# Attention plus soft mixture of experts on eight cores: own epsilon on VectorE, logits ahead of qkv, two filler products, maxima spread by transposes, shared buffers and a new step order

### What does this kernel compute?

```python
xn = layernorm(x)                                    # x: (8, 512, 128)
# attention, 16 heads of 8
q, k, v = split(xn @ w_qkv.T); q = rms_norm(q); k = rms_norm(k)
y = softmax(q @ k.T * 8 ** -0.5) @ v
y = y - sum(y * v / |v|) * v / |v|
attn = y @ w_proj.T
# soft mixture of experts, 64 experts of 32 slots
logits = einsum("bmd,dnp->bmnp", xn, phi)
dispatch = softmax(logits, axis=0)                   # over the batch of 8
combine = softmax(logits.reshape(b, m, n * p), -1)
slots = einsum("bmd,bmnp->bnpd", xn, dispatch)
ffn = einsum("bnpd,bmnp->bmd", einsum("bnpd,nde->bnpe", slots, W) + b, combine)
out = x + attn + ffn
```

### What does the change do?

The lists get a new order, of which the start matters most:

```diff
-WARM_UP = 12
+WARM_UP, AFTER_FIRST = 14, 2
 PE:
-    xT0 qkv0 qkv1 qkv2 qkv3 L0 L1 L2 L3 L4 L5 xT1 L6 stackT0 L7 stackT1 xT2 D0 stackT2 D1 stackT3 A0 A1 xT3 D2 D3 A2
+    xT0 L0 qkv0 qkv1 qkv2 qkv3 L1 L2 L3 L4 L5 xT1 L6 L7 xT2 D0 stackT0 stackT1 D1 stackT2 D2 xT3 A0 A1 stackT3 D3 D4
 VectorE:
-    stats0 phi0 norm0 wq xT0 stats1 phi1 stats2 stats3 rmsA norm1 rmsB diff1 rmsC split0 norm2 xT1 diff2 split1 norm3
-    xT2 D0 diff3 stats4 stats5 D1 xT3 norm4 stats6 norm5 diff4 diff5 D2 xT4 stats7 norm6 diff6 xT5 D3 D4 norm7 D5
-    diff7 max1 xT6 D6 D7 xT7 D8 D9 max2 D10 max3 D11 D12 D13 D14 own D15 D16 low0 max4 max5 D17 D18 D19 Y0 low1 D20
+    stats0 phi0 norm0 wq xT0 stats1 phi1 stats2 stats3 rmsA norm1 rmsB diff1 norm2 rmsC diff2 xT1 split0 xT2 split1
+    norm3 diff3 stats4 D0 xT3 stats5 norm4 diff4 stats6 norm5 D1 diff5 xT4 D2 D3 norm6 stats7 xT5 diff6 D4 D5 D6 norm7
+    xT6 diff7 D7 xT7 D8 D9 D10 own D11 D12 max1 D13 max2 D14 D15 D16 D17 D18 D19 D20 max3 D21 D22 Y0 low0 D23 low1
```

The epsilon of the own tokens is added on VectorE, TensorE gets fillers, a logits step puts both low products last, and the row maxima go over all partitions by transposes of a broadcast column:

```diff
+            def warm(count):
+                for n in range(count):
+                    nc.tensor.matmul(ring[:, n % RING_SLOTS, 0, 0:P], ident[:], ident[:], start=True, stop=True)
...
                 last.then_inc(bank_filled, 1)
+                if n == 0:
+                    warm(AFTER_FIRST)
...
-                for n in range(2):
-                    s = slice((2 * u + n) * P, (2 * u + n + 1) * P)
+                pieces = [slice((2 * u + n) * P, (2 * u + n + 1) * P) for n in range(2)]
+                for n, s in enumerate(pieces):
                     nc.tensor.matmul(dst[:, n, :], phi_h[:, s], xT_h[:, 0, :], start=True, stop=False)
                     pe.wait_ge(phil_out[2 * u // SUB], 1)
                     nc.tensor.matmul(dst[:, n, :], phi_l[:, s], xT_h[:, 0, :], start=False, stop=False)
-                    read_done(pe, ("xT", 0))
+                read_done(pe, ("xT", 0))
+                for n, s in enumerate(pieces):
                     last = nc.tensor.matmul(dst[:, n, :], phi_h[:, s], xT_l[:, 0, :], start=False, stop=True)
...
             def maxima_to_all(step):
-                pe.wait_ge(diag_out, TT)
-                for t in range(TT):
-                    last = nc.tensor.matmul(dst[:, t * P:(t + 1) * P], ones[:], diag[:, t, :], start=True, stop=True)
+                read_done(pe, ("maxT", 0))
+                for t in range(TT):
+                    last = nc.tensor.transpose(dst[:, t * P:(t + 1) * P], row_max[:, t:t + 1].to_broadcast([P, P]), ident[:])
...
# VectorE, end of token_stats
+                if n == 0:
+                    dve.wait_ge(aggr_out, TT)
+                    nc.vector.tensor_scalar(rstd[:, 0, :], mean_var[:, 0, :, 1], LN_EPS, None, ALU.add).then_inc(own_eps, 1)
# VectorE, row_maxima
-                for t in range(TT):
-                    nc.vector.tensor_scalar(diag[:, t, :], ident[:], row_max[:, t:t + 1], None, ALU.mult).then_inc(diag_out, 1)
# GpSimd, inverse_std
-                gp.wait_ge(aggr_out, (n + 1) * TT)
-                nc.gpsimd.tensor_tensor(rstd[:, n, :], mean_var[:, n, :, 1], eps[:], ALU.add).then_inc(eps_out, 1)
+                if n == 0:
+                    gp.wait_ge(own_eps, 1)
+                else:
+                    ... # as before
```

More of the change, by code:

```diff
@@ L72 @@
 PE_TEXT = """
-    xT0 qkv0 qkv1 qkv2 qkv3 L0 L1 L2 L3 L4 L5 xT1 L6 stackT0 L7 stackT1 xT2 D0 stackT2 D1 stackT3 A0 A1 xT3 D2 D3 A2
[L74 to L77, removed]
+    xT0 L0 qkv0 qkv1 qkv2 qkv3 L1 L2 L3 L4 L5 xT1 L6 L7 xT2 D0 stackT0 stackT1 D1 stackT2 D2 xT3 A0 A1 stackT3 D3 D4
+    A2 pv0 xT4 A3 D5 A4 A5 pv1 xT5 D6 A6 A7 pv2 D7 A8 pv3 A9 A10 xT6 D8 D9 pv4 A11 A12 xT7 D10 pv5 A13 A14 D11 D12 pv6
+    A15 A16 D13 D14 D15 pv7 D16 D17 D18 D19 D20 A17 D21 D22 D23 Y0 D24 D25 D26 slots0 D27 D28 D29 D30 D31 D32 A18 A19
+    y0 pv8 A20 A21 Y1 D33 pv9 A22 A23 D34 D35 D36 D37 D38 D39 D40 maxT pv10 pv11 A24 A25 maxB D41 D42 D43 D44 D45 A26
+    A27 slots1 D46 D47 D48 pv12 A28 A29 pv13 y1 A30 A31 D49 D50 D51 D52 D53 Y2 pv14 pv15 D54 Y3 D55 slots2 C0 C1 y2 C2
     AOT C3 slots3 C4 y3 C5 proj C6 C7
@@ L80 @@
 ACT_TEXT = """
[L81 to L85, removed]
+    phi0 xT0 phi1 qkv0 qkv1 qkv2 phi2 qkv3 L0 L1 phi3 L2 rmsS L3 values L4 xT1 L5 L6 L7 xT2 D0 stackT0 stackT1 D1
+    stackT2 D2 xT3 A0 A1 stackT3 D3 D4 A2 A3 xT4 D5 A4 A5 xT5 D6 A6 A7 D7 A8 A9 yT0 xT6 A10 D8 D9 A11 A12 D10 xT7 A13
+    A14 D11 D12 own A15 A16 D13 D14 disp0 D15 D16 D17 D18 D19 D20 squares A17 D21 D22 D23 disp1 D24 D25 D26 disp2 D27
+    D28 D29 yT1 D30 D31 D32 A18 A19 A20 A21 D33 A22 A23 D34 D35 D36 D37 disp3 D38 D39 D40 A24 A25 yT2 D41 D42 D43 D44
+    D45 A26 A27 disp4 D46 D47 D48 A28 A29 A30 A31 D49 D50 D51 disp5 D52 yT3 D53 comb0 D54 D55 disp6 comb1 disp7 comb2
     comb3
@@ L88 @@
 DVE_TEXT = """
-    stats0 phi0 norm0 wq xT0 stats1 phi1 stats2 stats3 rmsA norm1 rmsB diff1 rmsC split0 norm2 xT1 diff2 split1 norm3
-    xT2 D0 diff3 stats4 stats5 D1 xT3 norm4 stats6 norm5 diff4 diff5 D2 xT4 stats7 norm6 diff6 xT5 D3 D4 norm7 D5
-    diff7 max1 xT6 D6 D7 xT7 D8 D9 max2 D10 max3 D11 D12 D13 D14 own D15 D16 low0 max4 max5 D17 D18 D19 Y0 low1 D20
-    D21 D22 D23 D24 slots0 D25 D26 y0 max6 D27 D28 D29 D30 D31 D32 D33 max7 Y1 vnorm D34 D35 low2 maxT D36 D37 D38
-    maxB D39 D40 sub0 low3 sub1 D41 D42 D43 sub2 D44 D45 slots1 y1 D46 low4 Y2 D47 D48 D49 D50 D51 low5 D52 Y3 D53 D54
-    D55 slots2 fin y2 low6 AOT low7 sub3 slots3 y3 proj out
+    stats0 phi0 norm0 wq xT0 stats1 phi1 stats2 stats3 rmsA norm1 rmsB diff1 norm2 rmsC diff2 xT1 split0 xT2 split1
+    norm3 diff3 stats4 D0 xT3 stats5 norm4 diff4 stats6 norm5 D1 diff5 xT4 D2 D3 norm6 stats7 xT5 diff6 D4 D5 D6 norm7
+    xT6 diff7 D7 xT7 D8 D9 D10 own D11 D12 max1 D13 max2 D14 D15 D16 D17 D18 D19 D20 max3 D21 D22 Y0 low0 D23 low1
+    max4 D24 max5 D25 D26 max6 slots0 D27 D28 vnorm y0 D29 D30 D31 Y1 D32 D33 low2 D34 D35 max7 D36 D37 maxT D38 D39
+    low3 maxB D40 D41 sub0 sub1 sub2 D42 D43 D44 D45 slots1 D46 D47 low4 D48 D49 D50 y1 sub3 Y2 D51 D52 low5 Y3 D53
+    D54 D55 slots2 fin y2 low6 AOT low7 slots3 y3 proj out
 """
@@ L150, in program @@
         disp_l = nc.alloc_sbuf_tensor_at("disp_l", [P, 2, TT, CW], F32R, offset=at_acc)
-        ident, ident16, ones = sb("ident", [P, P]), sb("ident16", [P, P], F16), sb("ones", [P, P])
+        ident, ident16 = sb("ident", [P, P]), sb("ident16", [P, P], F16)
         x = sb("x", [P, TT, C])
-        xn = sb("xn", [P, TT, C])
+        at_Y, Y = next_place(), sb("Y", [P, TT, H, VC])
+        xn = nc.alloc_sbuf_tensor_at("xn", [P, TT, C], F32, offset=at_Y)
         dx = sb("dx", [P, 2, TT, C])
@@ L161, in program @@
         y = sb("y", [P, ST, CZ])
-        slots_sb = sb("slots_sb", [P, CW])
         stats, mean_var = sb("stats", [P, NCORES, TT, 6]), sb("mean_var", [P, NCORES, TT, 2])
@@ L165, in program @@
         eps = sb("eps", [P, TT])
-        wq_h, wq_l = sb("wq_h", [P, 3 * C], F32R), sb("wq_l", [P, 3 * C], F32R)
+        at_wq, wq_h, wq_l = next_place(), sb("wq_h", [P, 3 * C], F32R), sb("wq_l", [P, 3 * C], F32R)
+        mean_sq, rms, rms_step = sb("mean_sq", [P, P]), sb("rms", [P, P]), sb("rms_step", [P, P])
+        yT_sb = nc.alloc_sbuf_tensor_at("yT_sb", [P, 2, NT], F32, offset=at_wq)
         wp = sb("wp", [P, C])
         work = sb("work", [P, 2, TT, C])
-        mean_sq, rms, rms_step = sb("mean_sq", [P, P]), sb("rms", [P, P]), sb("rms_step", [P, P])
         stackT = sb("stackT", [P, 2, NHG, NT], F16)
         V1 = sb("V1", [P, TT, VW])
-        yT_sb = sb("yT_sb", [P, 2, NT])
-        Y = sb("Y", [P, TT, H, VC])
         vv, dots, inv_den = sb("vv", [P, TT * H]), sb("dots", [P, TT * H]), sb("inv_den", [P, TT * H])
@@ L180, in program @@
         AOT = dx[:, 0].rearrange("p t c -> p (t c)")
-        diag = top[:, 1].rearrange("p (t m) -> p t m", t=TT)
+        slots_sb = dx[:, 1].rearrange("p t c -> p (t c)")
         max_all = top[:, 0]
@@ L210, in program @@
         bank_read, stats_out, aggr_out, norm_out = sem("bank_read"), sem("stats_out"), sem("aggr_out"), sem("norm_out")
-        eps_out = sem("eps_out")
+        eps_out, own_eps = sem("eps_out"), sem("own_eps")
         wq_out, rms_out, split_out = sem("wq_out"), sem("rms_out"), sem("split_out")
-        sum_out, top_out, rmax_out, diag_out = sem("sum_out"), sem("top_out"), sem("rmax_out"), sem("diag_out")
+        sum_out, top_out = sem("sum_out"), sem("top_out")
         vv_out, fin_out, invZ_out, total_out = sem("vv_out"), sem("fin_out"), sem("invZ_out"), sem("total_out")
@@ L418, in maxima_to_all @@
                 dst = bank_slot(step)
-                pe.wait_ge(consts, 3)
-                pe.wait_ge(diag_out, TT)
+                read_done(pe, ("maxT", 0))
                 for t in range(TT):
-                    last = nc.tensor.matmul(dst[:, t * P:(t + 1) * P], ones[:], diag[:, t, :], start=True, stop=True)
+                    last = nc.tensor.transpose(dst[:, t * P:(t + 1) * P], row_max[:, t:t + 1].to_broadcast([P, P]), ident[:])
```

(21 more changed lines are left out.)

### What did one profiled run look like?

One profiled execution on the slowest core, in us unless ns is written; L12 is line 12 of the kernel. 1 busy time (PEld: TensorE's weight loads), 2 busy tenths in 40 slices (PEclk: granted clock), 3 DMA queues, 4 the chain that ended last, 5 costly groups with the idle time before them and its releaser, 6 DMA issues.

```text
span 168.6 us, 2854 instructions; the slowest of 8 cores (167.5 to 168.6 us)
## 1 busy us (share of the span) xinstructions
PE 162.0 (96%) x1020; PEld 120.3 (71%) x1020; DVE 143.3 (85%) x242; ACT 139.3 (83%) x154; POOL 15.9 (9%) x31
## 2 busy tenths in 40 slices
PE   6889979999999999999999999999999999999993
PEld 6678867764657767587868585857885488899893
DVE  0798999999999998989759999599995989999314
ACT  3157978999999989998999889989998999995400
POOL 4307810350200000000000000000000000000000
PEclk9969999999999999999999999999999999999999
DMA  5894750000029300000006000000000600000002
GB/s 147 214 301 172 136 93 0 0 0 0 6 76 282 140 0 6 0 0 0 4 0 249 0 0 0 4 0 2 0 0 4 229 19 4 0 2 4 0 0 62
DMA packets 5293, 9.09 MB, mean 54 GB/s; under 512 B 416, under 2 KB 3232, under 8 KB 4768
## 3 DMA queue, kind: packets, MB, share of 16 engines
q1 hardware_dynamic: 5280, 8.91, 18.4%
HBM read 8.65 MB, written 0.26 MB: 53 GB/s over the span
## 4 chain that ended last, share of the span: by engine, by line
PE 86%; DVE 8%; DMA 2%; ACT 1%; POOL 1%; issue 1%; DVEq 0%; POOLq 0%
PE ring L273 17%; PE ring L275 15%; PE ring L274 15%; PE pvb L374 9%; PE ring L452 6%; PE ring L360 4%; PE pvb L452 2%; PE bank L393 2%; PE bank L406 2%; PE bank L395 2%; PE bank L300 2%; PE bank L394 2%; DMA x<-x_own 2%; DVE xn_other L652 1%; DVE work L684 1%; PE bank L384 1%
## 5 line engine op out<-in xcount | busy, mean ns | idle before, releaser
L736 DVE SCALAR_TENSOR_TENSOR acc<-E,acc 128x1024 f32<-128x1024 f32 x48 | 58.1, 1219 | 6.8 <-ACT E L551 6.3
L551 ACT ACTIVATE E<-ring 128x1024 f32<-128x1024 f32 x56 | 56.1, 1031 | 3.5 <-PE ring L275 2.8
L273 PE MATMUL ring<-phi_h,xT_h 128*128 128x512 f32 x112 | 45.7, 408 | 0.0
L275 PE MATMUL ring<-phi_h,xT_l 128*128 128x512 f32 x112 | 43.8, 391 | 0.0
L274 PE MATMUL ring<-phi_l,xT_h 128*128 128x512 f32 x112 | 43.7, 390 | 0.0
L544 ACT ACTIVATE probs<-ring 128x1024 f32<-128x1024 f32 x32 | 31.6, 1033 | 2.1 <-PE ring L360 1.3
L273 PEld LDWEIGHTS ring<-phi_h,xT_h 128*128 128x128 f32 x112 | 21.0, 188 | 7.6 <-ACT E L551 2.1
L275 PEld LDWEIGHTS ring<-phi_h,xT_l 128*128 128x128 f32 x112 | 21.0, 188 | 4.7
L274 PEld LDWEIGHTS ring<-phi_l,xT_h 128*128 128x128 f32 x112 | 21.1, 188 | 3.8
L374 PE MATMUL pvb<-probs,V 128*32 128x512 f32 x128 | 16.2, 601 | 0.0
L452 PE MATMUL ring<-y,LT 128*128 128x129 f32 x96 | 13.2, 275 | 0.0
(11 more groups left out here) (125 smaller groups left out, 223.0 us busy)
## 6 DMA issues: line engine op xcount, KB each, us to landing
W_sb<-W SPq DMA_DIRECT2D x4, 1024.0 KB, 6.5
W_sb<-x_rest SPq DMA_DIRECT2D x7, 256.0 KB, 7.9
acc<-phi SPq DMA_DIRECT2D x4, 256.0 KB, 6.5
y<-b SPq DMA_DIRECT2D x4, 256.0 KB, 6.5
x<-x_own SPq DMA_DIRECT2D x1, 256.0 KB, 3.1
out<-x SPq DMA_DIRECT2D x4, 64.0 KB, 1.6
work<-wq_t SPq DMA_DIRECT2D x1, 192.0 KB, 5.2
wp<-wp_t SPq DMA_DIRECT2D x1, 64.0 KB, 7.3
```

What stands on the lines that cost most here:

```text
L273: nc.tensor.matmul(dst, st_h, mv_h, start=True, stop=False)
L275: return nc.tensor.matmul(dst, st_l, mv_h, start=False, stop=True)
L551: nc.scalar.activation(E[:, d % E_RING, :], src, ACT.Exp).then_inc(ring_read, 1)
L736: nc.vector.scalar_tensor_tensor(out=dst, in0=E[:, d % E_RING, :], scalar=MOST, in1=dst, op0=ALU.min, op1=ALU.add).then_inc(sum_out, 1)
```

### How long did it take before?

| | before |
|---|---|
| median of 3 runs | 170.71 us (170.59 to 190.4) |
| profiled execution: its time / span of the slowest core | 170.39 us / 168.6 us |
| TensorE matmul busy (PE) | 162.0 us, 96% |
| VectorE busy (DVE) | 143.3 us, 85% |
| ScalarE busy (ACT) | 139.3 us, 83% |
| GpSimd busy (POOL) | 15.9 us, 9% |
| chain that ended last | PE 86%, DVE 8%, DMA 2% |

### Faster or slower?

Change in run time: -0.82%.

| | before | after |
|---|---|---|
| median | 170.69 us | 169.12 us (168.96 to 169.38, 4 runs) |
| ratio | 1 | 0.9918, 95% interval 0.990 to 0.9936 |
| profiled execution / span of the slowest core | 170.39 / 168.6 us | 168.96 / 167.2 us |

The changed kernel is 0.8% faster by the ratio, and its median is 1.57 us lower; forecast were 2.55 us. Run again beside the kernel before on one chip it had the ratio 0.9935 (0.9913 to 0.9958).

A forecast was written before the change was run, and what follows sets the result against it. TensorE was taken to set the end; 1.8 us at the start, 0.45 for the maxima and 0.3 for the middle made 2.55 us off 170.71, predicting 168.1 us, range 166.9 to 169.9.

The forecast's parts named there:

- TensorE sets the end, so only gaps and removed products count: From first transposes at about 7 us to the last combination TensorE has few real gaps; moves smaller than a gap gain nothing.
- Fillers keep the clock: At the qkv products: with the clock kept, starts 0.32 us apart should shrink to 0.17, nine or so products winning up to 1.4 us.
- The epsilon on VectorE releases the power 0.35 us earlier: At the start: a four-column add on VectorE replaces GpSimd's add, which holds the power until 5.69 us; about 0.35 us earlier.
- VectorE's chain of q and k moves up by 0.9 us, with the logits ahead of qkv filling a wait: Before xT1: chain only 0.9 us earlier, so TensorE waits about 1 us; logits fill some 0.3 us of the low-token wait.
- The order ahead of the stack transposes fills 0.9 us: At 24.08 us the stack transposes wait for VectorE's split; D0 put ahead of them fills about 0.9 us of idling.
- The 0.3 us forecast for the middle: In the middle of the kernel, the new order trims perhaps 0.3 us of waits for ring slots.
- The maxima by transposes save 0.45 us: At the maxima: transposes cost 0.44 instead of 0.89 us and spare VectorE four small products; 0.45 us in the sum.
- Attention steps in pairs as the way to a slower kernel: Attention: pairs overfill the ring, late maxima delay VectorE's ratios, giving 174.5 us; chance 0.07 of slower by over 2%.
- the 1.8 in the sum: Start of the kernel: 1.8 us entered in the sum, with TensorE expected 1.6 to 2 us ahead by 31 us.

### Why the forecast had the right range and too large a gain

**Main cause of the outcome.** The kernel is 1.57 us faster by its median. Most of it comes from the new step order, whose parts other than the early logits step, among them the D step in TensorE's gap ahead of the stack transposes, take 1.33 us off the span. The filler products add 0.78 us: they stop the fall of TensorE's clock to its low level (a granted clock of about 0.5) that some cores of the kernel before had for some 3 us at the qkv products. And 0.74 us are lost again by the logits step ahead of qkv. The sum, in mean spans of the cores at full clock, and for the kernel before also of those with the fall:

| from | to | mean span |
|---|---|---|
| cores with the clock lowered, before | cores at full clock, before | 168.68 to 167.90 us |
| fillers alone | also epsilon, maxima, low products last, shared buffers | 167.91 to 167.65 us |
| that | also the new order, but qkv ahead of the logits | 167.65 to 166.32 us |
| that | also logits ahead of qkv: the changed kernel | 166.32 to 167.06 us |

The steps are -0.78, -0.26, -1.33 and +0.74 us, together 1.62 us less. These are means over cores, while the time is that of the slowest; that the sum comes so near to 1.57 us is in part chance. One entry of the list, the logits step ahead of qkv, lost again a third of what fillers and order won. The kernel before measured 167.90 us at full clock on one chip and 167.66 on another, so a step across chips, the last one above all, is known to 0.25 us or so. On the chip of the 166.32 us the changed kernel without its fillers had 166.95 us on the 11 cores that kept the clock, 0.63 us more, and at the step where the wait stands the traces differ by 0.93 us.

**TensorE sets the end, so only gaps and removed products count: right.** Fillers add work and gain time; busy shares did not change (96% both).

**Fillers keep the clock: right in mechanism, too large in size.** The forecast took up to 1.4 us from half the pace of nine qkv products. They do run 0.32 us apart at the low level and mostly 0.17 at the high one. But the last nine took 2.76 us on core 4 with the fall and 1.89 on core 1 without it, 0.87 us less: at full clock the third qkv step starts 0.39 us behind the product ahead of it, and so not every product gains. Only some cores had the fall (74 of 128 spans), and it cost such a core 0.78 us at the end: core 4 reached the transposes of the first difference (step xT1) at 21.15 us and core 1 at 19.89, of which 0.35 us was a later start. The fall was in every execution of the kernel before, and the slowest core is the time, so the 0.78 us still counted nearly whole: with the fillers alone the kernel took 170.1 instead of 170.8 us.

The Trainium skill, "TensorE: Matmul & The Clock Gate", Part 1, says that a clock gate lets the array's clock through at half or at full rate, by how busy the array has been recently. The traces agree as far as these falls go: in the changed kernel without fillers, products of 512 columns start 0.43 us apart on a core with the fall (granted clock 0.54 from 9.2 to 10.8 us) and 0.23 us apart on one at 1.

**The epsilon on VectorE releases the power 0.35 us earlier: wrong in size.** From the first statistics to the first normalised tokens the shortest cores took 2.65 us before and 2.57 after, 0.08 us. The forecast took GpSimd's add from one core's row, 0.48 us, on core 4, where VectorE's subtraction for phi had begun just ahead of it; on the seven other cores the add took 0.20 us, and VectorE's own takes 0.17. The power, 1.02 us at best and 1.32 to 1.56 us on some cores, stays, as does the handing over between the engines.

**VectorE's chain of q and k moves up by 0.9 us, with the logits ahead of qkv filling a wait: the step that failed.** The forecast gave the early logits 0.3 us, saw a wait of about 1 us for the first difference come, and put TensorE 1.6 to 2 us ahead at 31 us. The wait came, 1.2 us, but the chain did not move: the first difference was ready at 20.86 us on core 4 before and at 20.82 on core 1 after. So TensorE, which had been through with the same steps at 36.32 us on core 4 before, was so at 35.21 after, 1.1 us ahead. That is the better part of the missing microsecond. Counted from the first normalised tokens, the first difference took 14.1 us before on the cores with the fall, 13.3 on cores at full clock with timely loads, and 14.2 after (14.6 on one core): the early logits took from the chain what the kept clock had given it. A logits step puts 1.5 us of TensorE between the tokens and the first qkv product, and the qkv results feed the longest chain of the start: ScalarE's copies, VectorE's squares, GpSimd behind phi2's copy, the difference, the transposes of xT1. So TensorE's gain was turned into a wait of 1.2 us there, on all eight cores. With qkv put first again the chain was back at 13.3 to 13.6 us, the wait was gone and the transposes came at 20.03 instead of 20.96 us. The logits would have filled TensorE just as well behind qkv, where nothing waits for them.

**The order ahead of the stack transposes fills 0.9 us: right.** With the old order TensorE waited 1.05 us there for VectorE's split; in the new one a D step runs in that place and no such wait is left. All of the new order without the logits is worth 1.33 us of span. Some 1.0 us of it is there by 35 us: counted from the first normalised tokens, TensorE is through with the same steps after 28.8 us on core 1 before, at full clock, and after 27.8 with the new order and qkv first. The 0.3 us forecast for the middle fits what is left, but no run took the middle alone, so this stays argued.

**The maxima by transposes save 0.45 us: right at the spot.** The next product starts 0.53 instead of 0.99 us behind them. With epsilon and the rest the saving in spans is 0.26 us; which part gave something back was not tried.

**Attention steps in pairs as the way to a slower kernel: did not come.** The measured 169.12 us lies in the upper part of the range (166.9 to 169.9); the forecast of 168.1 promised 1 us too much, some 0.7 of it for the chain that did not move (1.1 us ahead instead of the 1.8 in the sum), the rest behind that point, where the runs do not part it.

### What carries over to other kernels?

When a tight engine gets a filler of useful work, ask who waits for the work behind it: put first what feeds the longest chain of other engines, and fill with what nobody waits for. Look at the clock of every core, not of one: a fall that hits some cores in each execution is in the time each time, and a few idle products behind the first short step can remove it. A wait that VectorE ends may hang on a third engine's queue, so follow a chain through every engine before pricing what moves it.

### What did the hardware show that was not expected?

- VectorE and GpSimd slow each other. The same squares (128x1024) took 2.04 us where GpSimd's subtraction of 128x512 (1.30 us) had begun 0.34 us ahead of them; where they had begun 0.56 us ahead of it they took 1.23 us, and the subtraction 1.82; the 128x128 tensor_scalar behind took 0.23 us with no subtraction beside it and 1.20 us with one. The Trainium skill, "GPSIMD Engine Reference", Key points, says that GpSimd shares its SBUF interfaces with VectorE and that they contend when a VectorE instruction reads two SBUF inputs or runs in a two-port mode. The squares, which read two inputs, agree; in which mode the tensor_scalar ran no row shows. These delays lie on the chain that ends at the first difference: with qkv first the squares took 1.72 us instead of 2.04.
- In the changed kernel without its fillers the clock fell on some cores and not on others in one execution of the same program: core 4 idled 0.90 us ahead of the transposes of its own tokens and 0.69 us ahead of the next step and fell, core 5 idled 0.28 and 0.69 us and did not. But core 7 idled 1.21 and 0.69 us and did not either, so the length of these two waits alone does not decide it.
